# Attention scores of 64-row products in two row tiles, with three-bank rings for maxima and exponentials

**Trace summary.** One profiled execution on the slowest core, in us unless ns is written; L12 is line 12 of the kernel. 1 busy time (PEld: TensorE's weight loads), 2 busy tenths in 40 slices (PEclk: granted clock), 3 DMA queues, 4 the chain that ended last, 5 costly groups with the idle time before them and its releaser, 6 DMA issues.

```text
span 620.0 us, 11998 instructions
## 1 busy us (share of the span) xinstructions
PE 540.7 (87%) x3257; PEld 249.5 (40%) x3258; DVE 452.5 (73%) x1069; ACT 386.9 (62%) x662; POOL 263.3 (42%) x534
## 2 busy tenths in 40 slices
PE   3458999959999999999999999999999943999960
PEld 1211223323433343343334334333333233999950
DVE  8558887938788879878887887888786153777750
ACT  2302677736766786677678677766667712788850
POOL 6300222223555436455633644522240442277774
PEclk9855999979999999999999999999999975999995
DMA  6313113831131114113111411221110003122200
GB/s 156 83 56 115 37 55 123 237 105 51 44 94 54 45 42 118 48 52 86 61 41 41 116 54 52 74 77 40 45 55 3 0 18 86 39 66 56 68 31 15
DMA packets 33358, 40.94 MB, mean 66 GB/s; under 512 B 7406, under 2 KB 25633, under 8 KB 33324
## 3 DMA queue, kind: packets, MB, share of 16 engines
q1 hardware_dynamic: 30476, 36.04, 19.4%
q0 software_dynamic: 2272, 4.24, 2.1%
q10 hardware_dynamic: 576, 0.27, 0.1%
HBM read 28.64 MB, written 11.51 MB: 65 GB/s over the span
## 4 chain that ended last, share of the span: by engine, by line
PE 77%; DVE 7%; DMA 5%; issue 4%; POOL 3%; SPq 2%; ACT 1%; POOLq 0%; ACTq 0%; DVEq 0%
PE ps L1223 20%; PE ps L1204 19%; PE ps L1211 16%; PE ps L1458 5%; PE ps L1467 5%; DVE negm L708 3%; PE ps L1238 2%; PE ps L1297 2%; PE ps L1268 1%; DMA ks<-k_parts 1%; DMA k_parts<-parts 1%; DMA qs<-mrow 1%; SPq L301 1%; PE ps L1255 1%; PE ps L1302 1%
## 5 line engine op out<-in xcount | busy, mean ns | idle before, releaser
L708 DVE TENSOR_REDUCE negm<-ps 128x1 f32<-128x512 f32 x480 | 312.5, 687 | 74.7 <-PE ps L1204 73.0
L1025 ACT ACTIVATE probs<-ps 128x1024 f32<-128x1024 f32 x256 | 252.4, 1022 | 124.4 <-PE ps L1211 123.2
L1204 PE MATMUL ps<-ks,qs 96*128 96x512 bf16 x480 | 184.7, 389 | 12.0 <-DMA qs<-mrow 6.4
L1211 PE MATMUL ps<-qs,ks 96*128 96x512 bf16 x512 | 154.3, 385 | 0.2
L1223 PE MATMUL ps<-probs,vs 128*32 128x512 f32 x1024 | 137.3, 608 | 0.2 <-ACT probs L1025 0.2
L1204 PEld LDWEIGHTS ps<-ks,qs 96*128 96x128 bf16 x480 | 46.2, 98 | 172.6 <-DVE negm L708 146.2
L506 POOL CAST negm_p<-negm 128x16 bf16<-128x16 f32 x32 | 6.3, 197 | 146.6 <-DVE negm L708 119.9
L1211 PEld LDWEIGHTS ps<-qs,ks 96*128 96x128 bf16 x512 | 49.6, 99 | 43.4 <-ACT probs L1025 5.2
L1135 ACT ACTIVATE rest<-ps,probs 128x128 f32<-128x128 f32 x156 | 45.0, 383 | 12.2 <-PE ps L1458 11.9
L612 POOL DMA_INDIRECT out<-oT,out_number x36 | 37.2, 1033 | 15.7 <-issue 10.5
L1458 PE MATMUL ps<-rest,probs 128*128 128x128 f32 x312 | 42.7, 281 | 0.1
(11 more groups left out here) (177 smaller groups left out, 596.0 us busy)
## 6 DMA issues: line engine op xcount, KB each, us to landing
qs<-q_parts SPq DMA_DIRECT2D x96, 96.0 KB
ks<-k_parts SPq DMA_DIRECT2D x32, 288.0 KB
q_parts<-parts SPq DMA_DIRECT2D x32, 96.0 KB, 2.5
k_parts<-parts SPq DMA_DIRECT2D x32, 96.0 KB, 2.5
probs<-routed SPq DMA_DIRECT2D x39, 65.0 KB, 1.8
x_sb<-z SPq DMA_DIRECT2D x8, 256.0 KB, 5.6
w_sb<-w SPq DMA_DIRECT2D x1, 2048.0 KB, 9.8
out<-oT,out_number POOLq DMA_INDIRECT x36, 2.3
```

What stands on the lines that cost most here:

```text
L708: V.tensor_reduce(negm[:, par, j, qb:qb + 1], ps[:, 4 + qb % 2, :], AX.X, ALU.max, negate=True)\
L1025: A.activation(probs[:, k:k + 2, :], ps[:, 2 * jp:2 * jp + 2, :], ACT.Exp, scale=SCALE)\
L1204: T.matmul(ps[:, 4 + qb % 2, :], qs[:, g, j, P * qb:P * (qb + 1)], ks[:, g, j, :], start=True, stop=True).then_inc(sm["max_ok"], 1)
L1211: last = T.matmul(ps[:, j, :], ks[:, g, j, P * kc:P * (kc + 1)], qs[:, g, j, :], start=True, stop=True)
```

**Starting point.**

- time, median of 3: 623.07 us
- the profiled execution: 621.76 us
- its span: 620.0 us
- TensorE busy: 540.7 us (87%)
- VectorE busy: 452.5 us (73%)
- ScalarE busy: 386.9 us (62%)
- GpSimd busy: 263.3 us (42%)
- share of the ending chain: PE 77%, DVE 7%, DMA 5%, issue 4%

**Computes.**

```python
def attention(z, ln_w, ln_b, W_qkv, b_qkv, W_proj, b_proj):   # z: 8 x 512 x 128
    zn = layernorm(z) * ln_w + ln_b
    qkv = (zn @ W_qkv + b_qkv).reshape(b, n, 3, 16, 8)
    scores = einsum('bhqd,bhkd->bhqk', q, k) * 8 ** -0.5
    attn = softmax(scores, axis=-1)
    msa = einsum('bhqk,bhkd->bhqd', attn, v)
    return z + msa_cat @ W_proj + b_proj
def ffn(x):                                  # 8 experts, the best one of each token
    weights = softmax(x @ gate_w + gate_b) * top1
    return sum_e weights[:, e] * (gelu(x @ w1[e] + b1[e]) @ w2[e] + b2[e])
x = layernorm(z + attention(z, ...))
out = layernorm(x + ffn(x))
```

**Modification.** The rows of a product are cut from 96 to 64: eight of the nine products of parts (8 channels each), so that two heads fit one above the other on 128 partitions, one in each row tile. Maxima are taken of these 64 rows. Scores get a second matmul that adds to the same bank: the ninth product and the maxima's rows, from tiles of their own (`k_low`, `q_low`), in the same row tile. Maxima and exponentials each go round a ring of three single banks; an exponential reads one bank of 512 columns where it read two. A step is now: maximum, the other work, maximum, two heads' scores, maximum, the value products, the rest of the other work, maximum, two heads' scores. The parts of q and k are written to memory already repeated for each product, and loads read them as they are; the rows of `k_low` and `q_low` are loaded per batch. The loops over batches are written out on every engine.

```diff
 PARTS = 3
+PAIRS = GRP // 2
+HALF = P // 2
+PRODUCTS = HALF // DH
+MAXES = GRP * QB
 MROW = PARTS * GRP * QB
-ROWS = PARTS * PARTS * DH
-KROWS = 96
+EXP_BANKS, MAX_BANKS = 3, 3
...
-BEFORE_PV = {(0, 1), (0, 2), (0, 3), (2, 2), (2, 3), (3, 0), (3, 1), (3, 2)}
...
-        q_parts = nc.dram_tensor("q_parts", (B, NG, PARTS, GRP * DH, S), BF16).ap()
-        k_parts = nc.dram_tensor("k_parts", (B, NG, PARTS, GRP * DH, S), BF16).ap()
+
+        q_rows = nc.dram_tensor("q_rows", (B, PRODUCTS, NG, GRP * DH, S), BF16).ap()
+        k_rows = nc.dram_tensor("k_rows", (B, PRODUCTS, NG, GRP * DH, S), BF16).ap()
...
-        qs = sb("qs", [KROWS, NG, GRP, S], BF16)
-        ks = sb("ks", [KROWS, NG, GRP, S], BF16)
+
+
+        qs = sb("qs", [P, NG, PAIRS, S], BF16)
+        ks = sb("ks", [P, NG, PAIRS, S], BF16)
+        q_low = sb("q_low", [P, 2, NG, PAIRS, S], BF16)
+        k_low = sb("k_low", [P, 2, NG, PAIRS, S], BF16)
...
+        def max_bank(v, i):
+
+            return EXP_BANKS + (MAXES * v + i) % MAX_BANKS
+
+        def exp_bank(s, i):
+
+            return (MAXES * s + i) % EXP_BANKS
...
+            def times(t):
+                return PARTS if t < PARTS - 1 else PARTS - 1
+
+            def store_parts(b, par, first, last, signal):
+
+                rows_ = slice(GRP * DH * first, GRP * DH * last)
+                n = GRP * DH * (last - first)
+                for t in range(PARTS):
+                    sp.dma_start(q_rows[b, PARTS * t:PARTS * t + times(t), first:last].rearrange("m g c n -> (g c) m n"),
+                                 parts[rows_, par, 0, t, :].rearrange("c (o n) -> c o n", o=1)
+                                 .to_broadcast([n, times(t), S])).then_inc(signal, 16)
+                for u in range(PARTS):
+                    sp.dma_start(k_rows[b, u:u + PARTS * (times(u) - 1) + 1:PARTS, first:last]
+                                 .rearrange("m g c n -> (g c) m n"),
+                                 parts[rows_, par, 1, u, :].rearrange("c (o n) -> c o n", o=1)
+                                 .to_broadcast([n, times(u), S])).then_inc(signal, 16)
...
+                for half in range(2):
+                    for to, of in ((qs, q_rows), (ks, k_rows)):
+                        sp.dma_start(to[HALF * half:HALF * (half + 1), g].rearrange("r j n -> r (j n)"),
+                                     of[b, :, g].rearrange("m (d h j) n -> m d h (j n)", d=DH, h=2)[:, :, half])\
+                          .then_inc(loaded[g], 16)
+
+            def load_low(b, first, last, signal):
+
+                for half in range(2):
+                    r = slice(HALF * half, HALF * half + DH)
+                    for to, of, m in ((q_low, q_rows, PARTS * (PARTS - 1)), (k_low, k_rows, PARTS - 1)):
+                        sp.dma_start(to[r, b % 2, first:last].rearrange("r g j n -> r g (j n)"),
+                                     of[b, m, first:last].rearrange("g (d h j) n -> d h g (j n)", d=DH, h=2)[:, half])\
+                          .then_inc(signal, 16)
...
+            def maximum(v, i):
+                if i == 0 and v >= 2:
                     dve.wait_ge(sm["nm_ok"], v - 1)
-                dve.wait_ge(sm["max_ok"], n + 1)
-                V.tensor_reduce(negm[:, par, j, qb:qb + 1], ps[:, 4 + qb % 2, :], AX.X, ALU.max, negate=True)\
-                 .then_inc(sm["max_used"], 1)
...
-            def exps(s, kc, jp):
-                n = 2 * QB * s + 2 * kc + jp
-                act.wait_ge(sm["pair_ok"], n + 1)
-                if not (isinstance(s, int) and s == 0 and kc < 2):
+            def exps(s, kc, j):
+                i = GRP * kc + j
+                act.wait_ge(sm["score_ok"], MAXES * s + i + 1)
+                if j == 0 and QB * s + kc >= 2:
                     act.wait_ge(sm["pv_ok"], QB * s + kc - 1)
-                k = GRP * (kc % 2) + 2 * jp
-                A.activation(probs[:, k:k + 2, :], ps[:, 2 * jp:2 * jp + 2, :], ACT.Exp, scale=SCALE)\
+                A.activation(probs[:, GRP * (kc % 2) + j, :], ps[:, exp_bank(s, i), :], ACT.Exp, scale=SCALE)\
                  .then_inc(sm["exp_ok"], 1)
...
-            def maximum_scores(v, g, j, qb):
-                n = GRP * QB * v + QB * j + qb
-                if not (isinstance(n, int) and n < 2):
-                    pe.wait_ge(sm["max_used"], n - 1)
-                T.matmul(ps[:, 4 + qb % 2, :], qs[:, g, j, P * qb:P * (qb + 1)], ks[:, g, j, :],
+            pe.wait_ge(sm["consts"], 3)
+
+            def maximum_scores(v, i, bank):
+                g, j, qb, half = v % NG, i // (2 * QB), i // 2 % QB, i % 2
+                r = slice(HALF * half, HALF * (half + 1))
+                T.matmul(ps[:, bank, :], qs[r, g, j, P * qb:P * (qb + 1)], ks[r, g, j, :],
                          start=True, stop=True).then_inc(sm["max_ok"], 1)
 
-            def scores(s, g, kc, j):
-                n = 2 * QB * s + 2 * kc + j // 2
-                if j % 2 == 0 and not (isinstance(n, int) and n < 2):
-                    pe.wait_ge(sm["exp_ok"], n - 1)
-                last = T.matmul(ps[:, j, :], ks[:, g, j, P * kc:P * (kc + 1)], qs[:, g, j, :],
-                                start=True, stop=True)
-                if j % 2:
-                    last.then_inc(sm["pair_ok"], 1)
+            def ahead(v, i):
+                if v >= UNITS:
+                    return
+                if MAXES * v + i >= 2 * MAXES + MAX_BANKS:
+                    pe.wait_ge(sm["max_used"], MAXES * v + i - MAX_BANKS + 1)
+                maximum_scores(v, i, max_bank(v, i))
+
+            def scores(s, kc, j):
+                b, g = s // NG, s % NG
+                keys = slice(P * kc, P * (kc + 1))
+                for half in range(2):
+                    i = GRP * kc + 2 * j + half
+                    r = slice(HALF * half, HALF * (half + 1))
+                    if MAXES * s + i >= EXP_BANKS:
+                        pe.wait_ge(sm["exp_ok"], MAXES * s + i - EXP_BANKS + 1)
+                    T.matmul(ps[:, exp_bank(s, i), :], ks[r, g, j, keys], qs[r, g, j, :], start=True, stop=False)
+                if kc == 0 and j == 0:
+                    pe.wait_ge(mrow_in[g], MROWS * (b + 1))
+                    if s == 0:
+                        pe.wait_ge(first_low, LOW)
+                    elif s == 1 or g == 0:
+                        pe.wait_ge(low_in[b % 2], LOW * (b // 2 + 1))
+                for half in range(2):
+                    i = GRP * kc + 2 * j + half
+                    r = slice(HALF * half, HALF * (half + 1))
+                    T.matmul(ps[:, exp_bank(s, i), :], k_low[r, b % 2, g, j, keys], q_low[r, b % 2, g, j, :],
+                             start=False, stop=True).then_inc(sm["score_ok"], 1)
...
                 for g in range(NG):
                     s = NG * b + g
-                    pe.wait_ge(mrow_in[g], MROWS * (b + 1))
-                    more = not (last and g >= 2)
+                    more = s + 2 < UNITS
                     if more:
                         pe.wait_ge(loaded[(g + 2) % NG], LOAD * (b + (g + 2) // NG + 1))
-
-                    def ahead(kc, qb):
-                        if more:
-                            maximum_scores(s + 2, (g + 2) % NG, kc, qb)
-
                     for kc in range(QB):
-                        ahead(kc, 0)
-                        scores(s, g, kc, 0)
-                        scores(s, g, kc, 1)
-                        ahead(kc, 1)
-                        scores(s, g, kc, 2)
-                        scores(s, g, kc, 3)
-                        ahead(kc, 2)
+                        ahead(s + 2, 4 * kc)
                         before_pv(b, g, kc, first, last, later)
-                        if (g, kc) in BEFORE_PV:
-                            ahead(kc, 3)
+                        ahead(s + 2, 4 * kc + 1)
+                        scores(s, kc, 0)
+                        ahead(s + 2, 4 * kc + 2)
                         if kc > 0:
                             pv(s, g, kc - 1)
                         elif not (first and g == 0):
                             pv(s - 1, (g - 1) % NG, QB - 1)
-                        if (g, kc) not in BEFORE_PV:
-                            ahead(kc, 3)
                         after_pv(b, g, kc, first, last, later)
+                        ahead(s + 2, 4 * kc + 3)
+                        scores(s, kc, 1)
...
-            slots(0, True, False, True)
-            with pe.Fori(1, B - 2) as b:
-                slots(b, False, False, True)
-            slots(B - 2, False, False, False)
-            slots(B - 1, False, True, False)
+            pe.wait_ge(sm["max_used"], 2 * MAXES)
+            pe.wait_ge(sm["ones_in"], 16 * 4)
+            for b in range(B):
+                slots(b, b == 0, b == B - 1, b < B - 2)
```

More of the change, by code:

```diff
@@ L210, in build @@
         parts_out = [sem(f"parts_out{k}") for k in range(2)]
+        low_in = [sem(f"low_in{k}") for k in range(2)]
+        first_low = sem("first_low")
         stored = [sem(f"stored{h}") for h in range(2)]
```

(172 more changed lines are left out.)

56 lines of the change are left out of this document (21 added, 35 removed).

**After the run.** Slower: a run takes 12.8% more time than it did.

The changed kernel took 705.89 us, the median of four runs (699.05 to 710.08), against 623.11 us before; the ratio is 1.128, with a 95% interval of 1.119 to 1.137. It is 83 us slower, where 605 us was predicted. The profiled execution took 699.05 us and has a span of 697.1 us.

The account below looks back on a forecast made before the run. It took TensorE as the bound before, then three nearly level engines tied by short rings: a round of about 3.0 us, about 3.1 with other work, saving about 0.16 us in 128 steps, 20 us; 605 us, between 584 and 628.

Parts of the forecast that it names:

- TensorE sets the pace: In attention before the change, TensorE is busy 69.86 of 70 us; 128 steps between about 60 and 480 us, about 3.27 each.
- Row tiles run together: In attention, four maxima cost two slots instead of four, scores stay at four; TensorE's work falls 0.44 us a step.
- ScalarE pays 0.35 us more a step: Exponentials in attention: four calls of 598 ns replace two of 1022, raising ScalarE from 2.45 to 2.8 us a step.
- The tightest round is 3.0 us: Attention step: two exponentials, release, value products, last maximum and first scores, and their way to ScalarE total about 3.0 us.
- With other work on that path about 3.1: Attention step: other work on the tightest round's path lifts it from about 3.0 to about 3.1 us.
- The strongest way to the other side: Attention: rings of three and single-bank calls stretch a step to 3.4 us, ending about 640 us; slower overall given 0.22.
- Row tiles one after the other: Attention matmuls: row tiles running in sequence would cost 0.9 us a step more, far over 700 us; held unlikely.
- The way to the first unit is 2 us longer: Start of attention: written repetitions of q and k lengthen the way to the first unit by about 2 us, an estimate.

**Why the prediction was wrong.**

**The main cause.** The change put the other work of a step (transposes of attention's output, q, k and v of a later batch, ranks for the routing) between the first two maxima, ahead of the step's scores. TensorE issues its matmuls in the order of the program. At such a piece it waits until ScalarE or VectorE has freed the bank, which stands behind exponentials, copies or maxima in their orders, and meanwhile no scores are made for ScalarE. With nothing changed but this work back behind the first scores, the kernel took 649.7 us instead of 705.9: 56 of the 83 us. The kernel before with nothing changed but this work moved to the front took 700.1 us (one run) instead of 623.5, a loss of the same kind without any other part of the change. In the trace the idle time of TensorE ahead of one group of transposes alone is 40.3 us in the changed kernel, 9.7 with the work put back, and 0.5 in the kernel before.

**Most of the rest.** Of the 26 us that are left, 21 went when the value products, and the rest of the other work behind them, were also moved behind the second two heads' scores (628.4 us). In the changed kernel they stand between the fourth exponential and the next scores for ScalarE, so that a round of two exponentials (1.08 us), a release (0.1), value products (1.0) and maximum, scores and their way to ScalarE (0.65) adds up to the plain step of 2.83 us. With the other work behind the first scores it lies in that round and adds its whole time: 3.42 us with 0.59 us of transposes, 3.89 with 1.06 us of q or k. The round is read from the timelines; the move of the value products bears it out in part, for steps with q or k fell to 3.77 us but plain ones grew to 3.04. The last 5 us were not separated. Nor do they measure what the steps still lose: a middle batch of that kernel takes 57.6 us against 54.9 before the change, and two gains elsewhere hide a part of that, 6.6 us at the start and 5.0 in the second batch (58.9 us instead of 63.9, for the kernel before waited there once for 6.39 us).

**"TensorE sets the pace."** Right for the kernel before: it was busy 69.86 of 70 us. Two figures of the working are off. Eight matmuls of 0.2 us and value products of 0.99 make 2.59 us and not 2.75, which asks for 0.22 each (what the starts show). And attention does not end at 480 us: the last value products start at 493.3, so that a step was 3.39 us on average, the wait of 6.39 us included.

**"Row tiles run together", so that TensorE's work falls by 0.44 us a step.** The overlap is right. In the changed kernel a maximum in one row tile starts at 274.36 us and scores in the other at 274.36, and maximum, four score matmuls and the next maximum start within 0.45 us. The size is not shown: TensorE's busy time fell from 540.7 to 517.4 us, 0.18 us a step, but the ends of matmuls are modelled, and every stretch of work before a wait has one. That it is busy only 54.76 of 70 us is mostly waiting. The page "TensorE: Matmul & The Clock Gate" of the Trainium skill (Part 3, packing small matmuls) has tiles of different row groups start about 4 ns apart; the trace agrees, with starts 0 to 10 ns apart. The same section says that matmuls keep program order, and that is what the main cause rests on: the trace shows no matmul passing one that waits. The page "TensorEngine Tiling (Array Packing)" of the Trainium skill (PSUM Bottleneck) warns that tiling speeds up TensorE but not what empties the banks. The trace agrees in part: VectorE is busy 452.1 us as before (452.5), ScalarE 407.6 (386.9), but neither was full either (47.20 and 43.90 of 70 us); they stood in a round with TensorE.

**"ScalarE pays 0.35 us more a step."** Too much. The mean of one call is 595 ns, but four in a row take 2.17 us, against 1.94 for two of two banks: 0.23 us. The two rings together, of which one needs the smaller calls, are worth more than these cost: with both undone, the kernel with the other work put back took 670.5 us instead of 649.7.

**"The tightest round is 3.0 us."** Right in kind; it measured 2.83 (two exponentials took 1.08, not 1.2), and plain steps did fall, from 3.14.

**"With other work on that path about 3.1."** This is the step that failed. The prediction knew 0.5 us a step of other work on TensorE, put 0.1 of it on the round and nothing for waits. In the changed kernel a step of the fourth batch is 67.8 / 16 = 4.24 us, 1.4 us over the plain one; with the work put back it is still 0.93 us over, and in the kernel before it was 0.29 (3.43 over 3.14). The prediction never asked, for each piece, where TensorE would stand when it came to it and what the piece waits for. In the kernel before these waits had passed by the time TensorE came to them (0.5 us in all ahead of the transposes that now wait 40.3), so they were in no row that the prediction read.

**"The strongest way to the other side": rings of three and single-bank calls, 640 us.** The wrong suspect: with both rings and the smaller calls undone the kernels got slower, 670.5 us instead of 649.7 with the other work put back, and 748.0 instead of 705.9 in the changed kernel (one run, in part at a lower clock). Row tiles one after the other did not occur.

**"The way to the first unit is 2 us longer."** Wrong in sign: the first value products start at 55.5 us instead of 63.3. The maxima of the first unit start at 30.63 instead of 32.76, when its rows have landed, and those of the second at 40.84 instead of 45.45. From the first scores (51.2 us, before 56.3) to the first value products it is 4.3 us instead of 7.1, with scores in pairs. In all kernels with the new loads these products start 6.6 to 8.1 us earlier. Which part of the new stores and loads does it was not tried.

**What to carry to other kernels.**

When the order of an engine's work changes, ask of every instruction that it issues out of the main line what that one waits for, where the releasing instruction stands in its engine's order, and who runs dry meanwhile. That the engine is full does not help: in the kernel before, with TensorE busy 69.86 of 70 us, the same placement cost 77 us. Price such a piece by its wait and by whether it lies in the new round (here exponentials, value products, scores), not by its length. Put work that waits for another engine behind the instructions that keep that engine busy, and move one thing at a time, for here the parts that gained (the earlier start, shorter plain steps) were hidden by pieces in the wrong place. No order that was tried made the whole faster than before.

**What the runs showed of the hardware.**

The granted clock of a stretch is a mean of two levels, 1.2 and 2.4 GHz. The changed kernel held 0.98 to 1.00 in attention with TensorE busy 54 to 55 of 70 us. With the rings also undone the clock was 0.90 on average between 100 and 500 us, with much the same busy share, 317 of 400 us, and stretches of 20 us varied between 0.75 and 1.00. The longest wait of TensorE in attention was 1.84 us in that kernel and 1.80 in the changed one, so that does not tell them apart either. With the other work put back as well the clock was 1.00 again, at 351 of 400 us.

```profile
360.00:380.00 20.00, 13.82 (x96) 3.97 (x92) 12.58 (x24) 9.91 (x14) 1.64 (x6) 0.98 0.09 28
...
460.00:480.00 20.00, 16.50 (x91) 6.47 (x91) 9.65 (x19) 10.16 (x14) 7.26 (x12) 0.75 0.08 27
```

Of these two stretches of that kernel the one with less busy time had the higher clock. This says nothing of a cause, for busy time itself grows at the lower level. The kernel before shows by how much, around its wait of 6.39 us (granted clock 1.00 from 96 to 128 us, 0.50 from 129 to 135.5):

```profile
121.55 0.59 PE L1211 MATMUL ps<-qs,ks 96*128 96x512 bf16 x2
...
130.41 0.61 PE L1204 MATMUL ps<-ks,qs 96*128 96x512 bf16 x1 [6.39 <-DMA qs<-mrow]
130.81 1.06 PE L1211 MATMUL ps<-qs,ks 96*128 96x512 bf16 x2
```

Two matmuls of scores took 1.06 us after the clock fell during this wait, and 0.59 before. What makes the clock fall in the kernel without rings was not tried.
